# Loading each ternary weight piece as two half-column DMAs in a quantized transformer block

**Profile.** One profiled execution on the slowest core, in us unless ns is written; L12 is line 12 of the kernel. 1 busy time (PEld: TensorE's weight loads), 2 busy tenths in 40 slices (PEclk: granted clock), 3 DMA queues, 4 the chain that ended last, 5 costly groups with the idle time before them and its releaser, 6 DMA issues.

```text
span 2315.7 us, 35817 instructions; the slowest of 8 cores (2308.4 to 2315.7 us)
## 1 busy us (share of the span) xinstructions
PE 1912.3 (83%) x11984; PEld 1062.6 (46%) x11984; DVE 1602.7 (69%) x2247; ACT 1068.5 (46%) x1621; POOL 367.8 (16%) x544
## 2 busy tenths in 40 slices
PE   0111586999999999998589899999898979999997
PEld 0111353667575675756344444444344434444443
DVE  3567653775766766655749999999977556868682
ACT  3878135666666665656644444444378500000000
POOL 0000001000000001010111111111121241515150
PEclk9755697999999999998689999999999989999998
DMA  9998476677677777666845555666699785757561
GB/s 311 335 328 280 129 259 235 228 252 243 222 240 243 241 244 241 221 220 233 294 142 185 177 189 185 193 203 200 200 295 318 251 294 192 233 173 235 178 232 45
DMA packets 90020, 527.84 MB, mean 228 GB/s; under 512 B 12528, under 2 KB 12784, under 8 KB 38640
## 3 DMA queue, kind: packets, MB, share of 16 engines
q1 hardware_dynamic: 38448, 264.42, 34.4%
q0 software_dynamic: 46784, 244.35, 31.6%
q10 hardware_dynamic: 4608, 16.78, 2.6%
HBM read 475.17 MB, written 50.33 MB: 227 GB/s over the span
## 4 chain that ended last, share of the span: by engine, by line
PE 51%; DVE 17%; DMA 15%; issue 10%; ACT 5%; DVEq 1%; POOL 0%; SPq 0%; ACTq 0%; POOLq 0%
PE bk L1262 17%; PE ac L1105 8%; PE ac L1092 8%; PE ac L1098 5%; DMA ss<-w 4%; PE bk L1220 3%; DMA ss<-wa 3%; DVE wr L510 3%; DVE wr L513 3%; DMA hq_d<-qb 3%; PE tp L1138 2%; PE op L1151 2%; PE sp L1125 2%; DMA ws<-wa 2%; DVE zz L721 2%
## 5 line engine op out<-in xcount | busy, mean ns | idle before, releaser
L1220 PE MATMUL bk<-wr,xf 128*128 128x512 bf16 x2048 | 453.0, 384 | 20.1 <-DVE wr L513 18.8
L1262 PE MATMUL bk<-w2q,hqT 128*128 128x512 bf16 x2048 | 451.8, 382 | 20.6 <-DVE w2q L513 13.7
L862 ACT ACTIVATE ss<-ss 128x2048 f32<-128x2048 f32 x162 | 309.1, 1908 | 127.7 <-DMA ss<-w 86.5
L1262 PEld LDWEIGHTS bk<-w2q,hqT 128*128 128x128 bf16 x2048 | 201.3, 98 | 270.8 <-issue 36.2
L1220 PEld LDWEIGHTS bk<-wr,xf 128*128 128x128 bf16 x2048 | 201.4, 99 | 267.8 <-issue 34.8
L936 ACT ACTIVATE pr<-sp,nb,qs 128x2048 bf16<-128x2048 f32 (+7 forms) x128 | 167.8, 1311 | 199.0 <-DVE nb L689 198.3
L686 DVE TENSOR_REDUCE mx<-sp 128x1 f32<-128x2048 f32 (+7 forms) x128 | 173.7, 1357 | 100.4 <-PE sp L1126 99.7
L1105 PE MATMUL ac<-wq,xqT 128*128 128x256 bf16 x2048 | 234.6, 275 | 9.9 <-ACT vv L915 6.5
L1092 PE MATMUL ac<-xqT,wq 128*128 128x512 bf16 x1024 | 234.1, 385 | 6.3 <-DVE wq L513 6.0
L513 DVE SCALAR_TENSOR_TENSOR wr<-ws,wsc,wr 128x1024 bf16<-128x1024 f32 x160 | 205.5, 1285 | 16.7
L1105 PEld LDWEIGHTS ac<-wq,xqT 128*128 128x128 bf16 x2048 | 200.1, 99 | 34.9 <-issue 10.9
(11 more groups left out here) (142 smaller groups left out, 2399.4 us busy)
## 6 DMA issues: line engine op xcount, KB each, us to landing
ss<-w POOLq DMA_DIRECT2D x128, 1024.0 KB, 7.0
ws<-w SPq DMA_DIRECT2D x128, 1024.0 KB, 5.9
ws<-wa SPq DMA_DIRECT2D x78, 1024.0 KB, 10.5
ss<-wa SPq DMA_DIRECT2D x18, 1024.0 KB, 17.0
xs<-x_all POOLq DMA_DIRECT2D x16, 1024.0 KB, 17.9
ss<-wp POOLq DMA_DIRECT2D x16, 1024.0 KB, 6.7
h_d<-hr POOLq DMA_DIRECT2D x128, 128.0 KB, 2.4
ws<-wp SPq DMA_DIRECT2D x16, 1024.0 KB, 6.9
```

The lines of the kernel that those rows point to most:

```text
L862: a.activation(buf[:, :], buf[:, :], AF.Abs, accum_out=cs[:, n:n + 1]).then_inc(a_sum.sem, a_sum.up(n))
L1220: m = te.matmul(bk[u % 6][:, :], xf[t][:, cc * P:(cc + 1) * P], wr[f % 2][:, cc * 512:(cc + 1) * 512], start=(cc == 0), stop=(cc == CC - 1))
L1262: m = te.matmul(bk[t][:, :], hqT[q][t][:, (fc % 16) * P:(fc % 16 + 1) * P], w2q[n % 4][:, e * 512:(e + 1) * 512], start=(fc == 0), stop=(f ...
```

**Timings so far.**

| what | value |
|---|---|
| median of the runs | 2326.2 us |
| profiled execution | 2317.22 us, span 2315.7 us |
| TensorE busy | 1912.3 us (83%) |
| VectorE busy | 1602.7 us (69%) |
| ScalarE busy | 1068.5 us (46%) |
| GpSimd busy | 367.8 us (16%) |
| chain that ended last | PE 51%, DVE 17%, DMA 15%, issue 10%, ACT 5% |
| all DMA traffic | 527.84 MB in 90020 packets, mean 228 GB/s |
| queue q1 | 38448 packets, 264.42 MB |
| load `ws<-w`, issue to landing | median 5.9 us, 128 of 1024 KB |
| load `ss<-w`, issue to landing | median 7.0 us, 128 of 1024 KB |

**Reference program.**

```python
xn = _layernorm(x)                                  # x: (4, 2048, 2048) f32
x = x + attn(xn, w_qkv, w_proj) + ffn(xn, w1, b1, w2, b2)

# attn and ffn use bit-linear layers; for w_qkv and w_proj
s = 1.0 / clip(mean(abs(w)), 1e-05)
wq = clip(round(w * s), -1, 1) / s                  # ternary weights
xq = clip(round(x * 127 / max|x|), -128, 127) * max|x| / 127
# attn: qkv = xq @ wq.T, 16 heads of 128, causal softmax, then the projection
# ffn:  h = gelu(bitlinear(xn, w1, b1)); out = bitlinear(h, w2, b2)
#       each bitlinear layer-norms and quantizes its input
```

**Patch.** Each load of a piece for the ternary pass becomes two loads of 1024 columns (512 KB) each. A half is issued when VectorE has done with the same half of the piece three before it. There are six semaphores in place of three, one for each half of each buffer, and VectorE waits ahead of each half for that half alone. The loads for the sums stay whole.

```diff
-    ld_w = ring("ld_w", 3)
+    ld_w = ring("ld_w", 6)
...
-    def piece_src(n):
+    def piece_src(n, lo=0, hi=2048):
         if n < NA:
-            return wa[n, :, :]
+            return wa[n, :, lo:hi]
...
             def load_piece(n):
                 if n < 3:
                     s.wait_ge(a_sum.sem, a_sum.at(45 + n))
-                else:
-                    s.wait_ge(v_tern.sem, v_tern.at((n - 3, 1)))
-                s.dma_start(out=ws[n % 3][:, :], in_=piece_src(n)).then_inc(ld_w.sem(n), 16)
+                for h in range(2):
+                    if n >= 3:
+                        s.wait_ge(v_tern.sem, v_tern.at((n - 3, h)))
+                    s.dma_start(out=ws[n % 3][:, h * 1024:(h + 1) * 1024],
+                                in_=piece_src(n, h * 1024, (h + 1) * 1024)).then_inc(ld_w.sem(2 * n + h), 16)
...
-                if h == 0:
-                    v.wait_ge(ld_w.sem(n), ld_w.full(n))
+                v.wait_ge(ld_w.sem(2 * n + h), ld_w.full(2 * n + h))
```

More of the change, by code:

```diff
@@ L289, in build_once @@
     g_xs = sig("g_xs")
-    def piece_src(n):
+    def piece_src(n, lo=0, hi=2048):
         if n < NA:
-            return wa[n, :, :]
+            return wa[n, :, lo:hi]
         if n < NA + N1:
-            return w1[n - NA, :, :]
+            return w1[n - NA, :, lo:hi]
         if n < NA + N1 + NPJ:
-            return wp[n - NA - N1, :, :]
-        return w2[n - NA - N1 - NPJ, :, :]
+            return wp[n - NA - N1, :, lo:hi]
+        return w2[n - NA - N1 - NPJ, :, lo:hi]
     def piece_dst(n, lo, hi):
```

**Estimate beforehand.** Ternary passes wait for TensorE over most of the span; loads set the pace only in the last attention group and at the w2 start. 2326.2 less 2.5 less 2, with about half a microsecond for better spread: 2321 us, range 2309 to 2331.

**Outcome.** Change in run time: +0.55%.

The changed kernel takes 2337.1 us (median of 4 runs, 2335.06 to 2340.88) against 2324.86 us of the kernel before in the same comparison: a ratio of 1.0055, with a 95% interval of 1.0035 to 1.0076. It is slower by 12.2 us. The profiled execution took 2337.87 us.

A forecast was written before the change was run, and what follows sets the result against it.

The forecast's parts named there:

- Over most of the span the weight loads bind nothing: Outside two stretches, ternary passes wait for TensorE, not loads; the change moves buffer traffic there without moving the end.
- A gain of 2 to 3 us in the last attention group: About 1076 to 1173 us: half pieces every slot even out ScalarE's sum-piece waits, saving 2 to 3 of 24.7 us.
- A gain of 2 us at the start of the w2 matmuls: First half passed while the second arrives would gain 3 to 4 us; the next piece caps it at about 2.
- the two late pieces: Start of w2 matmuls: one piece lands 37.3 us after issue, its pass ending 1885.27; the next lands at about 1890.4.
- The sum before the cap: Start of w2: after the last byte one half, 2.1 to 3.9 us, not 6.95; claimed gain 3 to 4 us.
- my strongest rival: Separate half DMAs move less well or hold back hqT loads and sum pieces: 12 us, 2338 us; slower by over 0.3%: 0.15.
- a load that takes 37.3 us at the start of w2: Load issued at 1840.90 behind the hqT loads of its queue; the rival had its 37.3 us grow by a fifth.

**Why the prediction was wrong.**

The forecast was a gain, 2321 us in a range to 2331; the kernel got slower, 2337.1 against 2324.86 us, a ratio of 1.0055.

**The main cause.** The change issues the first half of each piece earlier, when the same half of the buffer is done, and this puts 512 KB of traffic for which nobody waits yet into stretches where another load is waited for. With the column halves kept but both issued when the whole buffer is free, the ratio was 1.0009 (0.9995 to 1.0024): four fifths of the loss went with the early issue. Where it costs:

- In the w1 stage, 6.6 us. VectorE needs a block of attention output (`ql`, 512 KB) there one unit of work (about 3.5 us) after its load is issued. Before, whole pieces were issued 2.6 us before and 4.1 us after such a load; after the change a half piece is issued 0.7 us after it. The 64 `ql` loads of the 8 cores took 5.2 us by their mean before and 6.0 after, the slowest of them 6.4 and 8.1. VectorE's waits for the eight loads rose from 9.7 to 16.7 us by the mean of the cores, and the stage from 480.6 to 487.2. With only the eight half loads that meet them put back to the old time, the waits were 6.7 us, the stage 478.0 us and the ratio 1.0027. With the `ql` loads issued two units earlier the waits were zero, and the stage took 470.0 us with the change and 469.0 without it. In all eight kernels the stage less these waits is 469 to 472 us, and on the two cores of the changed kernel whose waits stayed at 9.4 us it took 480.6 and 479.9 us, as before the change: in this stage the waits are the whole loss.
- In the last attention group, 3.1 us: 96.6 us before, 99.7 changed, 96.1 with the halves issued at the old time. That the early issue causes it is shown by that last run, with one profile each. By which wait it does isn't: ScalarE's waits for the megabyte pieces of its weight sums were 24.9 us before, 26.9 changed, and still 27.1 at the old time.
- After the w1 stage, about 3 us. From the last w1 statistics to the end the 8 cores took 652.4 us before, 655.4 changed and 651.7 at the old time. The 3 us are lost by the start of the w2 matmuls, where a late piece now lands later (below).
- In attention group 0 nothing is shown. It took 3.4 us more, but it took 2.1 more also with one DMA of short rows at the old time, and at its end the kernel with both halves at the old time was as late as the changed one (479.7 and 479.9 us, 477.6 before).

**"Over most of the span the weight loads bind nothing."** True of the waits for the weight loads themselves, and this is the step that failed: the loss through other loads was put at nothing over most of the span. I asked only who waits for the loads that move, and not who waits for other loads at the time to which they move. The waits for `ql` were in the list of the profile before (11.1 us in 7 waits on the slowest core), and six of the eight loads stood in its chain, with 4.9 to 6.4 us each. What the runs showed in place of this nothing is 6.6 us in the w1 stage, and all of it in the waits for `ql`.

**A gain of 2 to 3 us in the last attention group, because an even spread means that no sum piece meets a full megabyte.** The sign was wrong, and so was the premise. The longest wait did fall, from 7.9 to 5.7 us by the mean of the cores, but there were 12.4 waits and not 10.9, and their sum rose from 24.9 to 26.9 us. Halves stayed in flight long enough to overlap: 11 to 13 of the 14 sum loads issued in this group, by core, still had at some moment a full megabyte or more of ternary loads in flight beside them. Before, a piece was issued only in about every second of the 16 slots, and for 27% of the group none was in flight; after, it was 12% (23% with both halves at the old time). The sum loads took 8.9 us to land by their mean before, 9.4 after, and 8.7 at the old time. That the quiet stretches had been worth more than the smaller pieces fits these numbers; no run tests it alone.

**A gain of 2 us at the start of the w2 matmuls.** The mechanism came in part: the first of the two late pieces was passed half by half. The second one, which TensorE stands at, was not: its two halves were both there when VectorE took the first, and from there to the end of the pass it took 4.2 us as before. What matters more is when the bytes came. Counted from the last w1 statistics, by the mean of the 8 cores (worked out from the starts and landings in the traces):

| us | before | changed | both halves at the old time |
|---|---|---|---|
| first late piece issued (its halves) | 174.5 | 180.1, 183.6 | 176.8, 179.0 |
| its last byte | 210.2 | 219.4 | 214.6 |
| end of its pass | 216.5 | 223.0 | 218.4 |
| end of the second piece's pass | 230.1 | 233.0 | 228.9 |

What follows the last byte of the first piece did shrink, from 6.3 to 3.6 us, but the byte came 9.2 us later, and TensorE's second piece was done 2.9 us later than before. With both halves at the old time it was done 1.2 us earlier: that much of the gain was there to be had. The prediction had taken the time of the last byte as unchanged. Why the pieces are issued later isn't traced further. (The sum before the cap, 6.95 us less 2.1 to 3.9, is 3.1 to 4.9 us and not 3 to 4.)

**Slower by shorter rows or more DMAs, my strongest rival.** It had 2338 us, close to the result by luck. It named two ways: halves of a row moving less well than one, and the halves holding back the loads beside them, so that ScalarE's waits in the last attention group and a load that takes 37.3 us at the start of w2 both grow by a fifth. The waits grew by 8% by the mean of the cores, and that load, 35.7 us from issue to landing by the mean before, took 35.5 us in its halves (they were issued later). A single DMA with the rows cut to 4 KB had a ratio of 0.9979 (0.9965 to 0.9993), so the first falls. The second is what happened, but through the time of issue and mostly at loads (`ql`) that I hadn't listed. Twice the DMAs and the 27648 packets more together, at the old time, cost at most 0.24%.

What stays open: at the old issue time the w1 stage still took 484.5 us, 3.9 more than before the change, with `ql` waits 3.2 us longer, though the whole kernel was hardly slower. No run separates this from the noise of one profile.

**What to carry to other kernels.**

An earlier prefetch isn't free where DMA traffic is dense: list the loads that some engine waits for on the chain, and look at what the new issue time puts beside each of them. The Trainium skill's page "Perfetto Trace Analysis", in "DMA Optimizations", says that splitting DMAs may let work start sooner if the DMA engines are mostly idle; these traces show the other side of that condition. Before the change the engines were 89% busy between 1076 and 1173 us on core 0 and 94% while one of the `ql` loads was in flight on core 3, and with the loads split and issued earlier the kernel lost. But the mean of a stage says little: over the whole w1 stage, where about half of the loss is, the engines were only 53 to 57% busy by core before the change. No run here shows a split where the engines are idle at the time of the split load. What paid here was to move the load that is waited for: eight `ql` loads issued two units of work (about 7 us) earlier in the kernel before gave 0.44% (0.9956, 0.9934 to 0.9977), more than the change had promised.

**What the runs showed of the hardware.**

- Rows of 4 KB were no slower than rows of 8 KB: with 24576 packets more a megabyte took the same 5.9 us to land, the queue's share of the engines' time went from 33.9 to 34.8% (mean of the cores), and the kernel's ratio was 0.9979.
- The engines' time that the page of the profile gives for a queue isn't a price per byte or per packet. For the same 264.4 MB it was 34.6% with 63024 packets (128 partitions, rows of 4 KB) and 45.6% with 41520 (64 partitions, rows of 8 KB).
- A `ql` load of 512 KB took 3.6 to 8.1 us to land in one execution of the changed kernel, with SyncE's loads beside it issued at the same distances in all but the first of the eight.
- A load of 64 partitions with rows of 8 KB took 7.5 us to land, and one of 128 partitions with rows of 4 KB 5.6 us, both 512 KB and both issued in pairs. A kernel with the first form for all its ternary pieces was 2.5% slower than with whole pieces.
